# Masks of both halves laid by ScalarE, both shifts ahead of the scores, weights transposed in parts: a gated cross-attention block with eight experts

## Chip, cores and metric

The kernel runs on 1 core of one Trainium2 chip, as one launch. The metric is device time in microseconds (us), the median of several executions; lower is better.

## What is computed

Each of 64 batches holds 128 tokens of 128 channels (`x`) and 77 context rows (`ctx`). First comes cross-attention with 16 heads of 8 channels, the queries being the layer-normalised tokens, then a mixture of experts: one shared and one of eight routed feed-forward nets per token, with weights rounded to three levels.

```python
q = einsum('bqhd,ed->bqhe', layernorm(x), Wq); k = einsum('bkhd,ed->bkhe', ctx, Wk)
p = where(mask == 0, -1e20, einsum('bqhd,bkhd->bhqk', q, k)) / sqrt(8)
x = x + tanh(g_x) * (softmax(p) @ v @ Wo.T + bo)
h = layernorm(x) * gamma + beta
probs = softmax(h @ router_w.T); top = argmax(probs); gate = max(probs)
w -> round(clip(w / mean|w|, -1, 1)) * mean|w|      # every weight row, shared and routed
x = x + tanh(g_f) * (silu(h @ sw1.T) @ sw2.T + gate * silu(h @ ew1[top].T) @ ew2[top].T)
```

## The kernel before

The program is written out by hand for five engines; each runs its list in order and waits on semaphores. There are two stages: attention, a loop over `t = 0..64` (`B = 64` batches, later pieces of a batch lying in later steps), and the experts, 36 pairs of tiles of tokens sorted by expert. The change lies in the loop; of the second stage it moves one wait.

**One step of the loop.** The 16 heads stand as four groups of four; group g has rows 32g to 32g+31 of TensorE's array. `scores(t, u)` (L1242) makes the scores of two groups (half `u`) in PSUM banks 0 and 1, on top of a mask that was put there first. VectorE's `take_max(t, u)` (L655) takes the row maxima. GpSimd's `split_max(t)` (L481 to L487) splits them in three bf16 parts, `transpose_max(t)` (L1251, one step later) turns them, and ScalarE's `copy_max` (L1049) copies them to `moving`. `scores_of_pairs(t, u)` (L1260) makes the same scores once more, transposed, in banks 2 to 5; `shift(t, u)` (L1273) adds the negative maxima by six matmuls; ScalarE's `exps(t, u)` (L1060) takes the exponentials. `weigh(t)` makes the sums (L1287, bank 7) and the weighted values (L1301), VectorE's `normalise` divides (L664, L668), `project` (L1328) multiplies by the output weights one step after that, and `residual` adds.

`u = 1` and `u = 0` of the pairs are interleaved with the next step's scores, as they use the other rows of the array. TensorE's order in step t is: `scores(t,0)`, `scores_of_pairs(t-1,1)`, `transpose_max(t-1)`, `project(t-3)`, `misc(t)`, `shift(t-1,1)`, `put_mask(t,1)`, `scores(t,1)`, `scores_of_pairs(t-1,0)`, `shift(t-1,0)`, `logits_by_expert` (L1346, every fourth step), `weigh(t-2)`.

**Masks.** For the first half ScalarE writes the mask in both banks (`lay_mask`, L1054) as soon as the maxima of the half before are taken; for the second half TensorE does it with two matmuls against the identity (`put_mask`, L1228).

**Odd jobs.** Steps come in quads (`QB = 4`), j = t mod 4. `misc(t)` uses bank 6: keys projected (j = 0, L1222), tokens transposed (j = 1, L1211), context transposed (j = 2, L1217), h transposed for the router (j = 3, L1339). ScalarE copies the result out. The router's logits are made at j = 3 in bank 6, copied by ScalarE (`copy_lgT`, L1029) in the same step, and turned by `project` at j = 0 (L1359).

**Weights.** VectorE sums, thresholds and rounds the nine experts' weights in steps 11 to 47; ScalarE scales the second layer's (`scale_w2`, L1093). TensorE turns an expert's four blocks (L1366, L1368) in one go: at t = 49, 50, 53, 54, 57 between `put_mask` and `scores(t,1)` (`WT_LATE`), at t = 58, 60, 61, 62 in `misc` (`WT_EARLY`). Where `b + 2` is in `WT_LATE`, the values of batch b go to bank 7, which also has the sums, and `normalise` then waits for both.

**Tables.** In steps 59 to 63 VectorE works out which expert the first 24 tiles belong to (L753 to L787), between `take_max(t,1)` and `normalise(t-2)`.

**GpSimd** in step t: `expand_keys` (L411), at j = 0 the second part of `root` (six instructions of L501), `make_vm` (L467), at j = 3 the first part of `root` (four of L501), from t = 16 on one `store_rows` (L510, an indirect DMA), `add_bias` (L475), `split_max(t)`.

Of the kernel before, what the change touches and what calls it, by code (L numbers as in the profile page):

```python
# [13 lines left out]
P = 128  # L14
# [5 lines left out]
G = H // GH  # L20
# [3 lines left out]
CH = 3  # L24
# [36 lines left out]
MASK_BY_ACT = 3  # L61
# [14 lines left out]
def build(nc, A):  # L76
    ctx = ExitStack()
    with ctx:
# [150 lines left out]
        wvo_psum, quantised, wT_psum, wT_copied = (sem(x) for x in ("wvo_psum", "quantised", "wT_psum", "wT_copied"))  # L229
        top_ready, gexp_ready = sem("top_ready"), sem("gexp_ready")  # L230
# [40 lines left out]
        WT_LATE = {B - 15: 0, B - 14: 1, B - 11: 2, B - 10: 3, B - 7: 4}  # L271
        WT_EARLY = {B - 6: 5, B - 4: 6, B - 3: 7, B - 2: 8}
# [289 lines left out]
        def _(dve):  # L562
# [174 lines left out]
            def ternary_w1(e):  # L737
# [3 lines left out]
                step(ins)  # L741
# [71 lines left out]
            for t in range(B + 1):  # L813
# [172 lines left out]
        def _(act):  # L986
# [108 lines left out]
            for t in range(B + 1):  # L1095
                q, j = t // QB, t % QB
                if 1 <= t < B + 1:
                    copy_max(t - 1)
                if j == 0 and q + 1 < NQ:
# [493 lines left out]
```

## Time and profile before

| what | value |
|---|---|
| median of 3 runs | 516.6 us (516.02 to 517.87) |
| the profiled execution | 516.36 us |
| its span, first to last instruction | 514.6 us |
| mean granted TensorE clock | 0.994 |
| PE busy, PEld busy | 489.1 us (95%), 411.9 us (80%) |
| DVE, ACT, POOL busy | 403.5 (78%), 350.1 (68%), 371.1 us (72%) |
| chain of waits: PE, DVE, POOL | 70%, 16%, 5% |

The span is 1.8 us shorter than the execution's time; what lies around it is not in the trace. The profiled execution lies 0.24 us under the median. PE is TensorE's matmuls, PEld its weight loads, DVE VectorE, ACT ScalarE, POOL GpSimd. A busy share is a mean over the span; the rows further down are from single steps, since the steps of a quad differ. The loop's first transposed maxima are at 19.83 us and its last at 369.14 us.

### The profile page before, as it was taken

The page shows a single profiled execution, that of the slowest core. Times are in us where ns is not written, and L with a number is a line of the kernel's source. Part 1 is how long each engine was busy: PE and PEld are TensorE (multiplying, and loading weights), DVE is VectorE, ACT ScalarE, POOL GpSimd, SP SyncE. Part 2 cuts the span into 40 slices and gives each one's busy share as a digit, 9 for nine tenths or more (in the row PEclk, how much of TensorE's full clock was granted, in tenths as well). Part 3 has the DMA queues.
Part 4 walks back from the last instruction along what each step waited for, and adds up shares of the span by engine and source line. Part 5 has one row for each costly group of instructions (what it writes and reads, how often), then busy time and mean ns, then how long its engine had stood idle before and what let it go on. Part 6 is the DMA issues. An engine that isn't in the chain of part 4 may idle for free.

```text
span 514.6 us, 21075 instructions
## 1 busy us (share of the span) xinstructions
PE 489.1 (95%) x8056; PEld 411.9 (80%) x8056; DVE 403.5 (78%) x1049; ACT 350.1 (68%) x774; POOL 371.1 (72%) x828
## 2 busy tenths in 40 slices
PE   7999899999999999999999999999989889999995
PEld 3577687788877888788887787787879789999995
DVE  7777778978788788788887566688778888888884
ACT  3655576676766676776777667655588877777773
POOL 7467888778777777878778676776755657576766
PEclk9999999999999999999999999999989999999999
DMA  6855041021120212202022020200151223323210
GB/s 162 224 136 140 28 129 54 14 80 43 48 66 26 70 33 65 68 27 62 27 79 59 18 68 13 67 13 19 40 119 44 84 70 102 96 72 91 69 39 32
DMA packets 53426, 34.65 MB, mean 67 GB/s; under 512 B 6002, under 2 KB 50750, under 8 KB 53328
## 3 DMA queue, kind: packets, MB, share of 16 engines
q1 hardware_dynamic: 48432, 24.72, 18.0%
q0 software_dynamic: 4320, 8.53, 4.6%
q8 instruction: 66, 1.08, 0.9%
q14 instruction: 32, 0.26, 0.2%
q10 hardware_dynamic: 576, 0.05, 0.1%
HBM read 24.16 MB, written 9.59 MB: 66 GB/s over the span
## 4 chain that ended last, share of the span: by engine, by line
PE 70%; DVE 16%; POOL 5%; issue 4%; DMA 2%; ACT 2%; SPq 0%; POOLq 0%; ACTq 0%; DVEq 0%
PE PS L1260 7%; PE PS L1242 7%; PE PS L1273 7%; PE PS L1287 6%; PE PS L1509 6%; PE PS L1513 5%; PE PS L1301 5%; PE PS L1328 5%; PE PS L1494 4%; PE PS L1487 4%; DVE rinv L664 4%; PE PS L1228 3%; DVE nm L655 3%; PE PS L1476 1%; PE PS L1251 1%
## 5 line engine op out<-in xcount | busy, mean ns | idle before, releaser
L655 DVE TENSOR_REDUCE nm<-PS 128x8 f32<-128x616 f32 x128 | 102.1, 798 | 42.3 <-PE PS L1242 29.3
L1260 PE MATMUL PS<-xT,kbd 32*104 32x128 f32 x1536 | 115.8, 282 | 0.0
L1060 ACT ACTIVATE shared<-PS 104x768 f32<-104x768 f32 x128 | 103.6, 809 | 4.0 <-PE PS L1273 4.0
L1242 PE MATMUL PS<-kbd,xT 32*128 32x308 f32 x512 | 100.8, 469 | 2.7 <-ACT PS L1054 2.7
L546 POOL DMA_INDIRECT out<-res,tin x71 | 72.0, 1014 | 36.3 <-issue 32.4
L1260 PEld LDWEIGHTS PS<-xT,kbd 32*104 32x104 f32 x1536 | 89.1, 164 | 0.3 <-ACT shared L1060 0.2
L510 POOL DMA_INDIRECT rows<-X,pos_i x64 | 66.3, 1036 | 21.5 <-issue 8.6
L664 DVE RECIPROCAL rinv<-PS 128x128 f32<-128x128 f32 x64 | 61.3, 957 | 25.0 <-PE PS L1287 18.1
L1273 PE MATMUL PS<-moving,pairsel 128*104 128x128 bf16 x768 | 66.4, 222 | 0.0
L1273 PEld LDWEIGHTS PS<-moving,pairsel 128*104 128x104 bf16 x768 | 54.2, 126 | 12.1 <-issue 0.4
L1242 PEld LDWEIGHTS PS<-kbd,xT 32*128 32x128 f32 x512 | 38.4, 183 | 31.6 <-issue 31.6
L1287 PE MATMUL PS<-shared,own 104*32 104x128 f32 x1536 | 54.9, 276 | 0.0
L1054 ACT CAST PS<-maskneg 128x616 f32<-128x616 bf16 x61 | 41.3, 678 | 19.3 <-DVE nm L655 18.9
L1301 PE MATMUL PS<-shared,vm 104*32 104x128 f32 x1536 | 54.0, 273 | 0.0
L1509 PE MATMUL PS<-W2T,shared 128*128 128x128 f32 x284 | 46.1, 286 | 0.8 <-ACT shared L1155 0.8
L481 POOL CAST nm<-nm 128x16 bf16<-128x16 f32 x64 | 13.4, 210 | 45.7 <-DVE nm L655 45.7
L411 POOL TENSOR_TENSOR kbd<-kp,rowsel 128x308 f32<-128x308 f32 x64 | 44.8, 703 | 1.1 <-ACT kp L1043 0.5
L1049 ACT CAST moving<-PS 48x128 bf16<-48x128 f32 x64 | 16.6, 259 | 42.3 <-PE PS L1251 41.8
L1513 PE MATMUL PS<-W2T,shared 128*128 x284 | 43.8, 277 | 0.0
L1301 PEld LDWEIGHTS PS<-shared,vm 104*32 104x32 f32 x1536 | 42.5, 110 | 0.8
L1287 PEld LDWEIGHTS PS<-shared,own 104*32 104x32 f32 x1536 | 39.2, 109 | 3.8 <-issue 0.2
L1155 ACT ACTIVATE shared<-PS,wabs 128x128 f32<-128x128 f32 x142 | 40.7, 380 | 0.0
(223 smaller groups left out, 1062.4 us busy)
## 6 DMA issues: line engine op xcount, KB each, us to landing
ctxq<-in_ctx SPq DMA_DIRECT2D x32, 154.0 KB
tin<-rows SPq DMA_DIRECT2D x71, 66.0 KB, 1.9
X<-in_x SPq DMA_DIRECT2D x7, 512.0 KB, 6.6
ctxp<-in_ctx SPq DMA_DIRECT2D x16, 154.0 KB
ctxq<-in_ctx SPq DMA_DIRECT2D x16, 104.0 KB
ctxq<-in_ctx SPq DMA_DIRECT2D x16, 102.0 KB
out<-res,tin POOLq DMA_INDIRECT x71, 2.3
w2n<-in_ew SPq DMA_DIRECT2D x1, 1024.0 KB, 5.7
```

The costliest lines, as they stand in the source:

```text
L510: nc.gpsimd.indirect_dma_start(out=A["rows"][:, :], out_offset=row_of(pos_i[:, b:b + 1]), in_=X[:, b, :], in_offset=None).then_inc((sorted ...
L546: nc.gpsimd.indirect_dma_start(out=A["out"].rearrange("b q d -> (b q) d"), out_offset=row_of(tin[:, k, a, ROW - 1:ROW]), in_=res[:, k, a, ...
L655: nc.vector.tensor_reduce(nm[:, b % 2, 2 * u * GH:2 * (u + 1) * GH].rearrange("p (g i) -> p g i", g=2), PS[:, 0:2, 0:GK].rearrange("p g (i ...
L664: nc.vector.reciprocal(rinv[:], PS[:, bank_of_sums(b), P:2 * P]).then_inc(rinv_done, 1)
L1060: nc.scalar.activation(PT[:, b % 2, 2 * u:2 * u + 2, :], PS[0:CR, 2 + 2 * u:4 + 2 * u, 0:CH * P], ACT.Exp, scale=float(1.0 / np.sqrt(HD))) ...
L1242: ins = nc.tensor.matmul(PS[:, v, 0:GK].rearrange("p (i k) -> p i k", k=SK), xT[r, q % 2, j * P:(j + 1) * P], kbd[r, q % 2, j, :, 0:SK], s ...
L1260: nc.tensor.matmul(PS[0:CR, 2 + g, c * P:(c + 1) * P], kbd[r, q % 2, j].rearrange("p i k -> p (i k)")[:, c * CR:(c + 1) * CR], xT[r, q % 2 ...
L1273: ins = nc.tensor.matmul(PS[0:CR, 2 + g, c * P:(c + 1) * P], pairsel[:, g].rearrange("p i k -> p (i k)")[:, c * CR:(c + 1) * CR], moving[: ...
L1287: ins = nc.tensor.matmul(PS[g * GR:(g + 1) * GR, bank, P:2 * P], own[:, c, :], PT[:, b % 2, g, c * P:(c + 1) * P], start=c == 0, stop=c == ...
L1301: ins = nc.tensor.matmul(PS[g * GR:(g + 1) * GR, bank, 0:P], vm[:, b % 2, c, g, :], PT[:, b % 2, g, c * P:(c + 1) * P], start=c == 0, stop ...
L1509: nc.tensor.matmul(PS[:, bank, 2 * a * P:(2 * a + 1) * P], h1s[:, s, f, a * P:(a + 1) * P], W2T[:, E, f, :], start=f == 0, stop=f == FB - 1)
L1513: ins = nc.tensor.matmul(PS[:, bank, (2 * a + 1) * P:(2 * a + 2) * P], h1r[:, s, a, f], W2T[:, bass.ds(e, 1), f, :].squeeze(1), start=f == ...
```

## The change

1. `MASK_BY_ACT` goes from 3 to 2, and ScalarE lays the mask of both halves (`lay_mask(b, u)`) from step 2 on; TensorE's `put_mask` stays for steps 0 to 2 alone, as `put_first_mask` and `put_second_mask`.
2. `shift(t-1,0)` moves from behind `scores_of_pairs(t-1,0)` to right behind `shift(t-1,1)`. It now opens the accumulation of its two banks, and the pairs close it.
3. The weights' transposes: 16 single blocks of the first layer in `misc` of every even step from 26 to 56 (`W1_AT`), four blocks at 58, and four blocks of the second layer each at 60, 61, 62 and 64. `WT_LATE` with its use of bank 7 is gone. ScalarE's copies go the same way. There are 36 transposes before and after.
4. The router's logits go to bank 7; ScalarE copies them at the head of the next step (j = 0), once `normalise(t-3)` has taken its reciprocal, and `project` waits for that copy.
5. ScalarE's order: the copies of odd jobs go behind the mask of the second half and `exps(t-1,1)`; `make_xn` and `make_h` go behind `exps(t-1,0)`.
6. VectorE's tables go ahead of `take_max(t,1)` in their steps.

```diff
-MASK_BY_ACT = 3
+MASK_BY_ACT = 2
...
-        WT_LATE = {B - 15: 0, B - 14: 1, B - 11: 2, B - 10: 3, B - 7: 4}
-        WT_EARLY = {B - 6: 5, B - 4: 6, B - 3: 7, B - 2: 8}
+        W1_AT = {B - 38 + 2 * k: k for k in range(2 * E)}
+        LAST_W1_AT = B - 6
+        W2_AT = {B - 4: 1, B - 3: 3, B - 2: 5, B: 7}
...
-            return 7 if b + 2 in WT_LATE or b == B - 2 else 6
+            return 7 if b == B - 2 else 6
...
             def copy_lgT(q):
                 act.wait_ge(lgT_psum, q + 1)
-                nc.scalar.copy(lgT[:], PS[:, 6, 0:P]).then_inc(lgT_copied, 1)
+                act.wait_ge(rinv_done, QB * (q + 2) + 2)
+                nc.scalar.copy(lgT[:], PS[:, 7, 0:P]).then_inc(lgT_copied, 1)
...
             for t in range(B + 1):
                 q, j = t // QB, t % QB
+                if j == 0 and q >= 3:
+                    copy_lgT(q - 3)
                 if 1 <= t < B + 1:
                     copy_max(t - 1)
+                if MASK_BY_ACT <= t < B:
+                    lay_mask(t, 1)
...
-                if t in WT_EARLY:
-                    copy_wT(WT_EARLY[t])
-                if 1 <= t < B + 1:
-                    exps(t - 1, 1)
+                if t in WT_SLOTS:
+                    copy_wT(t)
+                if MASK_BY_ACT < t + 1 < B:
+                    lay_mask(t + 1, 0)
+                if 1 <= t < B:
+                    exps(t - 1, 0)
                 if t == 4:
                     make_xn(2, 0)
...
                 ins = nc.tensor.matmul(PS[:, bank, 2 * P:2 * P + D], oT[:], WVO[:], start=True, stop=True)
...
+                pe.wait_ge(o_ready, b)
+                pe.wait_ge(x1_done, b)
                 for j in range(QB):
-                    ins = nc.tensor.matmul(PS[j * GR:(j + 1) * GR, 6, 0:P], RWT[:], hq[:, j * P:(j + 1) * P],
+                    ins = nc.tensor.matmul(PS[j * GR:(j + 1) * GR, 7, 0:P], RWT[:], hq[:, j * P:(j + 1) * P],
...
                 misc(t)
                 if 1 <= t < B + 1:
                     shift(t - 1, 1)
-                if t < B:
-                    put_mask(t, 1)
-                if t in WT_LATE:
-                    misc_free(t)
-                    transpose_weights(WT_LATE[t])
+                    shift(t - 1, 0)
+                if t < MASK_BY_ACT:
+                    put_second_mask(t)
                 if t < B:
                     scores(t, 1)
...
-                if 1 <= t < B + 1:
-                    shift(t - 1, 0)
                 if t < B and t % QB == 3 and t >= 2 * QB:
                     logits_by_expert(t // QB - 2)
```

The order of TensorE before, in step 50 (j = 2), from the maxima's transposes to the values (L1312 to L1318 are the ranks of the router, which `project` makes at j = 2):

```order
L1251 MATMUL PS<-identb,nm 48x128
L1328 MATMUL PS<-WVO,oT 128x128
...
L1217 MATMUL PS<-ident,ctxp 128x77 x4
L1273 MATMUL PS<-moving,pairsel 104x128 x6
L1228 MATMUL PS<-maskneg,identb 128x308 x2
L1366 MATMUL PS<-ident,w1n 128x128 x2
L1368 MATMUL PS<-ident,w2n 128x128 x2
L1242 MATMUL PS<-kbd,xT 128x308 x2
L1260 MATMUL PS<-xT,kbd 104x128 x6
L1273 MATMUL PS<-moving,pairsel 104x128 x6
L1287 MATMUL PS<-shared,own 32x128 x12
L1301 MATMUL PS<-shared,vm 32x128 x12
```

The same step in the change (L1296 is `shift`, L1263 `scores`, L1281 the pairs, L1311 and L1323 `weigh`, L1389 a first-layer block):

```order
L1272 MATMUL PS<-identb,nm 48x128
L1352 MATMUL PS<-WVO,oT 128x128
...
L1389 MATMUL PS<-ident,w1n 128x128
L1229 MATMUL PS<-ident,ctxp 128x77 x4
L1296 MATMUL PS<-moving,pairsel 104x128 x12
L1263 MATMUL PS<-kbd,xT 128x308 x2
L1281 MATMUL PS<-xT,kbd 104x128 x6
L1311 MATMUL PS<-shared,own 32x128 x12
L1323 MATMUL PS<-shared,vm 32x128 x12
```

The two mask matmuls and the four blocks are gone from ahead of the scores, twelve shift matmuls stand there in place of six, none stands behind the pairs, and one weight block stands ahead of the context's.

The order of ScalarE before, in steps 47 (j = 3) and 48 (j = 0):

```order
L1049 CAST moving<-PS 48x128
L1024 ACTIVATE hq<-PS,beta,gamma 128x512
L1060 ACTIVATE shared<-PS 104x768
L999 ACTIVATE xn<-X,nmr,rstd 128x128 x2
L1029 COPY lgT<-PS 128x128
L1054 CAST PS<-maskneg 128x2x308
L1060 ACTIVATE shared<-PS 104x768
L1093 ACTIVATE w2n<-w2n,wabs 128x256
L1049 CAST moving<-PS 48x128
```

The same in the change (L1059 is `lay_mask`, L1065 `exps`, L1105 `scale_w2`, L1054 `copy_max`):

```order
L1054 CAST moving<-PS 48x128 [waits shifted,nmT_psum]
L1059 CAST PS<-maskneg 128x2x308 [waits max_ready]
L1028 ACTIVATE hq<-PS,beta,gamma 128x512 [waits hT_psum]
L1065 ACTIVATE shared<-PS 104x768 [waits sums_done,pv_done,shifted]
L1059 CAST PS<-maskneg 128x2x308 [waits max_ready]
L1065 ACTIVATE shared<-PS 104x768 [waits sums_done,pv_done,shifted]
L1003 ACTIVATE xn<-X,nmr,rstd 128x128 [waits xT_psum]
...
L1105 ACTIVATE w2n<-w2n,wabs 128x256 [waits quantised]
L1034 COPY lgT<-PS 128x128 [waits rinv_done,lgT_psum]
L1054 CAST moving<-PS 48x128 [waits shifted,nmT_psum]
```

A second mask stands in each step, and the logits' copy now stands last in the chain of exponentials, normalised tokens and scaled weights, right ahead of the next step's maxima. GpSimd's and SyncE's orders are the same in both kernels; VectorE's differs only in steps 59 to 63.

## Rows read from the trace of the kernel before

**Rows 1.** Part 1 of the page: busy time of each engine.
```profile
PE 489.1 (95%) x8056; PEld 411.9 (80%) x8056; DVE 403.5 (78%) x1049; ACT 350.1 (68%) x774; POOL 371.1 (72%) x828
```
**Rows 2.** Timeline of PE, start and length in us: maxima of steps 1, 45, 49, 61, 64.
```profile
19.83 0.24 PE L1251 MATMUL PS<-identb,nm 128*48 128x128 bf16 x1
...
259.00 0.24 PE L1251 MATMUL PS<-identb,nm 128*48 128x128 bf16 x1
...
280.63 0.24 PE L1251 MATMUL PS<-identb,nm 128*48 128x128 bf16 x1
...
351.50 0.24 PE L1251 MATMUL PS<-identb,nm 128*48 128x128 bf16 x1
...
369.14 0.24 PE L1251 MATMUL PS<-identb,nm 128*48 128x128 bf16 x1
```
**Rows 3.** Timeline of PE, steps 46 and 47.
```profile
265.92 0.53 PE L1242 MATMUL PS<-kbd,xT 32*128 32x308 f32 x2
...
266.76 0.54 PE L1273 MATMUL PS<-moving,pairsel 128*104 128x128 bf16 x6
267.23 0.86 PE L1287 MATMUL PS<-shared,own 104*32 104x128 f32 x24
...
268.68 0.53 PE L1242 MATMUL PS<-kbd,xT 32*128 32x308 f32 x2
...
270.61 0.50 PE L1273 MATMUL PS<-moving,pairsel 128*104 128x128 bf16 x6
270.95 0.42 PE L1228 MATMUL PS<-maskneg,identb 128*128 128x308 bf16 x2
271.30 0.53 PE L1242 MATMUL PS<-kbd,xT 32*128 32x308 f32 x2
```
**Rows 4.** Timelines of PE, DVE and ACT: scores, maximum, mask, scores; steps 50, 3, 4.
```profile
289.38 0.53 PE L1242 MATMUL PS<-kbd,xT 32*128 32x308 f32 x2
...
290.22 0.80 DVE L655 TENSOR_REDUCE nm<-PS 128x8 f32<-128x616 f32 x1 [1.03 <-PE PS L1242]
...
291.05 0.68 ACT L1054 CAST PS<-maskneg 128x616 f32<-128x616 bf16 x1 [0.81 <-DVE nm L655]
...
32.84 0.68 ACT L1054 CAST PS<-maskneg 128x616 f32<-128x616 bf16 x1 [1.79 <-DVE nm L655]
...
33.66 0.53 PE L1242 MATMUL PS<-kbd,xT 32*128 32x308 f32 x2 [0.44 <-ACT PS L1054]
```
**Rows 5.** Timeline of POOL: the splits of steps 46 and 48.
```profile
267.70 0.20 POOL L481 CAST nm<-nm 128x16 bf16<-128x16 f32 x1 [1.19 <-DVE nm L655]
...
279.51 0.20 POOL L481 CAST nm<-nm 128x16 bf16<-128x16 f32 x1
```
**Rows 6.** Timelines of PE and DVE, steps 50 and 51: weights, reciprocal, projection.
```profile
288.80 0.44 PE L1366 MATMUL PS<-ident,w1n 128*128 128x128 f32 x2
...
292.38 0.96 DVE L664 RECIPROCAL rinv<-PS 128x128 f32<-128x128 f32 x1 [1.04 <-PE PS L1301]
...
293.72 0.49 PE L1328 MATMUL PS<-WVO,oT 128*128 128x128 f32 x2 [0.49 <-DVE oT L668]
```
**Rows 7.** Timelines of DVE and PE, steps 60 and 61: tables, then the projection.
```profile
349.68 0.23 DVE L749 TENSOR_TENSOR passed<-lower,full 128x64 f32<-128x64 f32 x1
...
351.20 0.18 DVE L767 TENSOR_SCALAR tile_e<-tile_f 128x24 int32<-128x24 f32 x1
...
352.75 0.49 PE L1328 MATMUL PS<-WVO,oT 128*128 128x128 f32 x2 [1.00 <-DVE oT L668]
```
**Rows 8.** Timeline of PE: the first tile of the second stage.
```profile
374.29 0.41 PE L1476 MATMUL PS<-ident,xh 128*128 128x128 f32 x2 [1.21 <-DVE xh L809]
```
**Rows 9.** Timeline of ACT, step 47: tokens, logits' copy, exponentials.
```profile
272.18 0.88 ACT L999 ACTIVATE xn<-X,nmr,rstd 128x128 f32<-128x128 f32 x2
273.11 0.27 ACT L1029 COPY lgT<-PS 128x128 f32<-128x128 f32 x1
...
273.88 0.81 ACT L1060 ACTIVATE shared<-PS 104x768 f32<-104x768 f32 x1
```

More of the change, by code:

```diff
@@ L840, in _ @@
                     sum_w1(SUMS_AT[t])
+                if t == B - 5:
+                    early_tiles()
+                if t == B - 4:
+                    early_sums()
+                    experts_of(0, EARLY, full_to)
+                if t == B - 3:
+                    rows_passed(EARLY, gap)
+                    early_rows()
+                if t == B - 2:
+                    count_done()
+                if t == B - 1:
+                    rest_bases()
                 batches, quads = STATS.get(t, (None, None))
@@ L1222, in project_keys, with put_first_mask, put_second_mask @@
                 nc.tensor.matmul(PS[:, 6, 0:QB * SK], MT[:], ctxT[:], start=True, stop=True).then_inc(kp_psum, 1)
-            def put_mask(b, u):
-                ge(pe, max_ready, 2 * b + u)
+            def put_first_mask(b):
+                ge(pe, max_ready, 2 * b)
+                for v in range(2):
+                    for g in range(G):
+                        nc.tensor.matmul(PS[g * GR:(g + 1) * GR, v, 0:GK], identb[:, g * GR:(g + 1) * GR],
+                                         maskneg[:].rearrange("p i k -> p (i k)"), start=True, stop=False,
+                                         tile_position=(0, g * GR), skip_group_check=True)
+            def put_second_mask(b):
+                pe.wait_ge(max_ready, 2 * b + 1)
                 for v in range(2):
@@ L1356, in logits, with transpose_w1, transpose_w2, transpose_weights @@
             def logits(q, bank=7):
-                pe.wait_ge(lgT_copied, q + 1)
                 return nc.tensor.transpose(PS[:, bank, LG:LG + P], lgT[:], ident[:])
-            def transpose_weights(e, bank=6):
-                if e == 0:
-                    pe.wait_ge(w2_scaled, NE)
-                for f in range(FB):
-                    nc.tensor.transpose(PS[:, bank, f * P:(f + 1) * P], w1n[:, e, f, :], ident[:])
-                for f in range(FB):
-                    ins = nc.tensor.transpose(PS[:, bank, F + f * P:F + (f + 1) * P], w2n[:, e, f * P:(f + 1) * P], ident[:])
+            def transpose_w1(e, f, at):
+                pe.wait_ge(w1_ternary, e + 1)
+                return nc.tensor.transpose(PS[:, 6, at * P:(at + 1) * P], w1n[:, e, f, :], ident[:])
+            def transpose_w2(e, at):
+                for f in range(FB):
+                    ins = nc.tensor.transpose(PS[:, 6, (at + f) * P:(at + f + 1) * P], w2n[:, e, f * P:(f + 1) * P], ident[:])
+                return ins
+            def transpose_weights(t):
+                if t in W1_AT:
+                    ins = transpose_w1(W1_AT[t] // FB, W1_AT[t] % FB, 3)
+                elif t == LAST_W1_AT:
+                    pe.wait_ge(w2_scaled, NE)
+                    for f in range(FB):
+                        transpose_w1(E, f, f)
+                    ins = transpose_w2(0, FB)
+                else:
+                    transpose_w2(W2_AT[t], 0)
+                    ins = transpose_w2(W2_AT[t] + 1, FB)
                 ins.then_inc(wT_psum, 1)
@@ L1464, in _ @@
                     weigh(t - 2)
+                if t + 1 <= MASK_BY_ACT:
+                    put_first_mask(t + 1)
             def load_experts(first_tile, n):
```

83 lines of the change are left out of this document (39 added, 44 removed).

## The prediction

> **What bounds the kernel now.** I began with the busy times of the engines [rows 1]: PE has 95% of the span, so it seems that each matmul taken off PE is time won. The timelines of the single steps say otherwise.
>
> First the pace. T(t) is the start of the maxima's transpose in step t. T(45) to T(49) is 21.63 us [rows 2], one quad of the loop in its quiet part. From T(1) to T(49) the mean quad is 260.80 / 12 = 21.73; from T(49) to T(61) it is 70.87 / 3 = 23.62; the last three steps, T(61) to T(64), take 17.64 [rows 2].
>
> Then GpSimd in a quad. From the split of step 46 to that of step 48 it takes 11.81 us [rows 5]. The first of them waited for the maximum; the second shows no wait, and nor did anything on GpSimd between them but the 0.5 us ahead of one indirect DMA and the 0.16 ahead of the other. So in the steps j = 3 and j = 0, with `root`'s ten small operations, **GpSimd is the bound**, at 72% of the span. From the second split to T(49) another 1.12 passes [rows 2, 5], in which the split is finished that PE then transposes. Of 21.63 us, 12.93 belong to GpSimd, and nothing in the change touches its list. The other 8.70 run from T(45) to the split of step 46 [rows 2, 5], through steps j = 1 and j = 2, and there PE and the masks decide.
>
> Last the mask's chain. Scores to maximum is 0.84, maximum to ScalarE's mask 0.83; where PE truly waited for that mask, its scores began 0.82 after the mask had [rows 4]. That is 2.49 from the scores of one half to those of the next, whatever PE does.
>
> **The change, part by part.**
>
> *First half (scores u = 1 to the next scores u = 0).* It took PE 2.76, and the shift in it 0.47 [rows 3]. Without the shift PE is through in 2.29, but the mask comes after 2.49. So the half falls by 0.27, not by 0.47, and 0.20 turns into a wait for ScalarE. Only at j = 3, where the logits stand between, does PE need it all.
>
> *Second half.* From the shift to the scores it was 0.34 for six shift matmuls and 0.35 for the two of the mask [rows 3]. Now it is two shifts. The first costs 0.34. The second is followed by fp32 matmuls, as the old one behind the pairs was: 0.47 [rows 3]. Bounds are 0.34 and 0.47; I take 0.47, the row with the same kind of successor. The half is 0.81 for 0.69: +0.12 (-0.01 at the other bound). ScalarE's new mask needs 2.49 from the scores u = 0, and PE is busy longer there, so it is covered; if VectorE is late with the maximum, that shows as a wait of these scores.
>
> *Maximum.* The split of step 46 came 1.78 after the scores [rows 3, 5]; by the chain it is 0.84 + 0.83 = 1.67 at best: -0.10, as nothing stands before it on VectorE that is not there now.
>
> *A quad* holds, outside GpSimd's 12.93, two second halves, one first half and one such maximum: 8.70 + 0.24 - 0.27 - 0.10 = 8.57, so 21.50. What PE saves at j = 3 and j = 0 it waits for GpSimd.
>
> At this place a rule speaks for another sum. The Trainium skill, Perfetto Trace Analysis, section Identifying the Most-Contended Engine, takes the engine with the highest occupancy as the bound, PE by its weight loads, and calls occupancy a fair measure for GpSimd. PEld has 80% here and GpSimd 72%, so by that page PE's relief counts in full, 62 steps x 0.35 = 21.7, and the time would be near 494.7. The split's row, with no wait before it, disagrees, and I go by the row.
>
> *First-layer blocks.* Four blocks took 0.58 ahead of the scores of step 50 [rows 4, 6], so one is 0.15. From step 26 on one lies in `misc` at j = 2, in the 8.57: quad 21.65. The one at j = 0 lies beside GpSimd. ScalarE's copies of 128 columns go ahead of a mask that waits for its maximum anyway; without that cover each would cost under 0.27, the time of the logits' copy of the same size [rows 9].
>
> *Steps 1 to 49:* 6 x 21.50 + 6 x 21.65 = 258.9 for 260.80: **-1.9**.
>
> *Steps 49 to 61.* Here the old kernel pays for its weights in two ways: 0.58 ahead of the scores, and, since values and sums share bank 7, a reciprocal that waits 1.04 for the values, after which PE stands 0.49 before the projection [rows 6]. Both go. Two quads at 21.65. The third has four blocks at step 58 in place of four smaller transposes (0.3 more) and the tables. Those held the reciprocal in step 60: six instructions from 349.68 to 351.38, and PE waited 1.00 at the next projection [rows 7]. Ahead of the maximum they hold the mask's chain instead, where VectorE has some idle time: between 0 and 1.00, I take 0.3, as GpSimd covers part at j = 3 and j = 0. The third is 22.1. 2 x 21.65 + 22.1 = 65.4 for 70.87: **-5.5**.
>
> *Steps 61 to 64.* A fourth of a quad is 5.4; there are no more keys to expand on GpSimd, so 5.3 each, 15.9 for 17.64: **-1.7**.
>
> *After.* The last blocks stand in step 64, on PE's path to the second stage: **+0.6**. PE's first tile came after 1.21 of waiting [rows 8], put down to a normalised tile, but the tile's list of experts is read on PE just ahead of it; I count that wait as it is. The rest of the stage is not touched and moves as a whole.
>
> Steps 0 to 2 get eight mask matmuls of 32 columns for two of 128; four of them use different columns of the array, as the sums do. Nothing counted, under 0.5 in the range.
>
> Sum: 516.36 - 1.9 - 5.5 - 1.7 + 0.6 = **507.9 us**, against the profiled execution, which is 0.24 under the median.
>
> **Rivals.**
>
> *A. GpSimd has room* (0.12). If its 11.81 shrinks when PE no longer competes, or the splits start earlier than I think, PE and the mask's chain set every step: 0.15 less in each of four, 0.20 more at j = 3, so 21.63 - 0.80 = 20.83 a quad. That is 0.67 to 0.8 under the forecast, over 15 quads some 10.5: 497.4. For it: PE's 95% [rows 1]. Against it: no wait in the 11.81 [rows 5]. By the skill's rule named above the time is lower still.
>
> *B. Only the weights' part is won* (0.20). ScalarE has 41 us more to do (a mask of 0.68 [rows 4] in 61 steps); if its queue delays masks or maxima by a little everywhere, the loop's 1.9 goes and up to 0.3 a quad is added over 12 quads: 509.8 to 513.4. Against it: ACT's 68% [rows 1].
>
> *C. ScalarE's new order stops the projection* (0.06), slower than before. At j = 0 the projection now waits for the logits' copy, which stands behind mask, exponentials and tokens. From the scores u = 1 of j = 3 that is 1.67 + 0.68 + 0.81 + 0.88 + 0.27 = 4.31 at most [rows 4, 9]; PE would be there at 4.34 - 0.49 - 0.27 = 3.58 [rows 4, 6]. Up to 0.7 of waiting in 13 quads, over 0.5 more with `scale_w2` in three. Beside GpSimd's bound that is covered: PE needs some 0.7 less than GpSimd in these two steps. It decides from the point at which it exceeds that cover; if it comes on top, and the maxima's copy behind it loses as much again, 13 x 1.3 = 17 us are lost and the weights' gain does not make up for it: 518 to 525.
>
> *D. The change does not do what it says.* The order shows that it does: masks and blocks are gone from PE's steps.
>
> **How the numbers follow.** The forecast has 0.62. Its own range is 504 to 510.5: down by 0.25 a quad if the second shift costs 0.34 (15 quads, 3.9), up by the tables (0.7) and small waits (2). The range is 502 to 513: it takes in most of B and the lower bounds together, and leaves out A and C, 0.18. About 0.3%, 1.55 us, is what a measurement of this kernel can tell from no change. Faster by more (under 515.0): forecast, A, B nearly whole: 0.89. Same: 0.05, a bad B. Slower: 0.06, C.
>
> **What the new profile would show.** Right: GpSimd's splits of j = 2 and j = 0 stay 11.8 apart without a wait; a quad is 21.4 to 21.7 up to step 57, with no break at 49; PE now waits for the mask before scores u = 0 at j = 1 and j = 2, by about 0.2, and for the split at the transposes of the maxima; the reciprocals wait for sums alone; the projection's waits at 50, 51 and 61 are gone; shift to scores is 0.8. PE's busy time falls by some 20 us, the span by half of that. Wrong: GpSimd waits inside its two steps (A); the mask waits for ScalarE's queue and not for the maximum (B); projections at j = 0 wait for ScalarE by over 0.7 (C); or the second stage starts at another distance from T(64), which would mean that I misread what it waits for.

## The result and the profile after

The changed kernel takes 519.12 us (median of 20 runs, 515.79 to 523.03); the kernel before took 516.65 beside it (516.02 to 518.4). The ratio is 1.0043, 95% interval 1.0022 to 1.0064: slower by 0.4%, where 507.9 and a range of 502 to 513 were forecast. The profiled execution is 519.0, its span 517.3.

Busy times (part 1 of the page), the answer to [rows 1]:

```profile
PE 471.5 (91%) x7950; PEld 406.0 (78%) x7950; DVE 404.4 (78%) x1049; ACT 383.9 (74%) x840; POOL 372.4 (72%) x828
```

PE lost 17.6 us of work and ScalarE got 33.8 more; the span grew by 2.7. By the Trainium skill, Perfetto Trace Analysis, section Identifying the Most-Contended Engine, the engine with the highest occupancy is the one to relieve; the estimate of 494.7 that the prediction worked out by that rule lies 24 us under this trace.

The maxima's transposes of steps 1, 45, 49, 61 and 64 on PE (start and length in us), beside [rows 2]:

```profile
19.85 0.24 PE L1272 MATMUL PS<-identb,nm 128*48 128x128 bf16 x1
...
262.53 0.24 PE L1272 MATMUL PS<-identb,nm 128*48 128x128 bf16 x1
...
284.87 0.24 PE L1272 MATMUL PS<-identb,nm 128*48 128x128 bf16 x1
...
351.63 0.30 PE L1272 MATMUL PS<-identb,nm 128*48 128x128 bf16 x1
...
369.36 0.24 PE L1272 MATMUL PS<-identb,nm 128*48 128x128 bf16 x1
```

| stretch (us) | before | forecast | after |
|---|---|---|---|
| T(1) to T(49) | 260.80 | 258.9 | 265.02 |
| T(49) to T(61) | 70.87 | 65.4 | 66.76 |
| T(61) to T(64) | 17.64 | 15.9 | 17.73 |
| T(64) to the span's end | 145.46 | 146.1 | 147.94 |

Three places carry the loss.

**Step 48, and with it every j = 0.** ScalarE's list, and the projection on PE:

```profile
278.18 0.87 ACT L1003 ACTIVATE xn<-X,nmr,rstd 128x128 f32<-128x128 f32 x2
278.94 0.50 ACT L1105 ACTIVATE w2n<-w2n,wabs 128x256 f32<-128x256 f32 x1
279.34 0.25 ACT L1034 COPY lgT<-PS 128x128 f32<-128x128 f32 x1
...
278.80 0.24 PE L1272 MATMUL PS<-identb,nm 128*48 128x128 bf16 x1 [0.20 <-POOL nm L490]
279.74 0.46 PE L1352 MATMUL PS<-WVO,oT 128*128 128x128 f32 x2 [0.70 <-ACT lgT L1034]
```

The copy of the logits comes behind exponentials, tokens and `scale_w2`. PE waits 0.70 for it with its transposes of maxima done. GpSimd's splits of steps 46 and 48 are as far apart as in [rows 5], 11.81, again with no wait before the second:

```profile
271.47 0.20 POOL L484 CAST nm<-nm 128x16 bf16<-128x16 f32 x1 [0.94 <-DVE nm L658]
...
283.28 0.21 POOL L484 CAST nm<-nm 128x16 bf16<-128x16 f32 x1
```

So the quad from T(45) to T(49) is 8.94 + 11.81 + 1.59 = 22.34, where the forecast had 8.72 + 11.81 + 1.12. GpSimd's stretch is as it was, but it does not cover PE's wait: PE comes 0.47 late after the second split, and 0.22 is lost in steps j = 1 and j = 2. Without `scale_w2` (steps 28, 32, 36) the same wait is 0.38 to 0.39.

**Step 60.** VectorE's tables, the maximum behind them, and PE:

```profile
346.12 0.20 DVE L753 TENSOR_TENSOR passed<-lower,full 128x64 f32<-128x64 f32 x1
...
348.42 0.80 DVE L658 TENSOR_REDUCE nm<-PS 128x8 f32<-128x616 f32 x1
...
345.99 0.53 PE L1263 MATMUL PS<-kbd,xT 32*128 32x308 f32 x2
...
350.07 0.88 PE L1263 MATMUL PS<-kbd,xT 32*128 32x308 f32 x2 [1.72 <-ACT PS L1059]
```

The maximum begins 2.43 after its scores, not 0.84 [rows 4], and the next scores wait 1.72 for the mask. They then take 0.88 for 0.53. The stretches show why (the figure after POOL's busy time is the granted clock):

```profile
344.00:350.00 6.00, 4.17 (x84) 3.62 (x84) 5.29 (x14) 2.91 (x6) 4.82 (x14) 1.00 0.03 11
350.00:357.00 7.00, 6.93 (x71) 6.14 (x75) 3.76 (x11) 2.89 (x6) 2.33 (x5) 0.51 0.04 12
```

After the wait PE ran for 7 us at the lower of its two levels (1.2 for 2.4 GHz). Steps 60 and 61 take 7.44 and 7.18.

**The second stage.** SyncE's first load of a tile, VectorE and PE, the answer to [rows 8]:

```profile
371.10 4.94 SPq L353 DMA_DIRECT2D tin<-rows  x8
...
373.58 0.60 DVE L813 TENSOR_SCALAR xh<-tin 128x128 f32<-128x128 f32 x2 [1.67 <-DMA tin<-rows]
375.70 0.61 DVE L813 TENSOR_SCALAR xh<-tin 128x128 f32<-128x128 f32 x2 [1.52 <-DMA tin<-rows]
376.22 0.95 DVE L667 RECIPROCAL rinv<-PS 128x128 f32<-128x128 f32 x1
...
374.88 0.41 PE L1512 MATMUL PS<-ident,xh 128*128 128x128 f32 x2 [1.36 <-DVE xh L813]
377.55 0.49 PE L1352 MATMUL PS<-WVO,oT 128*128 128x128 f32 x2 [0.82 <-DVE oT L671]
```

VectorE waits 1.67 and 1.52 for tiles that are not yet there, and a reciprocal that PE needs stands behind them. The load was issued 4.64 after the store of rows 47 on GpSimd (366.46); before, it was 3.64 (365.76 to 369.40). The DMA queues from 1 to 2 us after that store's start (packets, MB, share of 16 engines):

```profile
q0 software_dynamic: 30, 0.06, 18.5%
q8 instruction: 1, 0.02, 5.9%
```

A packet of instructions moves among the store's 32 packets, and two of these come in the next us; before, it came one us later, when all 32 were through.

The late tile is not all of it. PE's last matmuls, and on GpSimd the first of the last 13 stores of the output and the last one, before and then after:

```profile
508.39 0.61 PE L1513 MATMUL PS<-W2T,shared 128*128 x4
495.56 0.98 POOL L546 DMA_INDIRECT out<-res,tin  x1 [2.66 <-issue]
511.69 0.98 POOL L546 DMA_INDIRECT out<-res,tin  x1 [0.30 <-issue]
...
509.88 0.61 PE L1549 MATMUL PS<-W2T,shared 128*128 x4
498.44 1.28 POOL L549 DMA_INDIRECT out<-res,tin  x1 [3.57 <-DVE res L932]
514.35 0.98 POOL L549 DMA_INDIRECT out<-res,tin  x1 [0.30 <-issue]
```

Counted from T(64), PE ends 1.27 later than before (141.13 for 139.86), but the last store starts 2.44 later (144.99 for 142.55). In the changed kernel the last 13 stores stand back to back, 0.30 apart, and the first of them starts at 129.08 for 126.42. Why it starts so much later is not shown.

### The profile page after: what moved, and what is told of

Read it like the earlier page. It is cut to its first block, busy times and chain, and to the rows that moved or that the text cites. A ratio compares the mean times of both kernels' runs of the same rounds, so it can differ in the third digit from the quotient of the medians.

```text
span 517.3 us, 20969 instructions
## 1 busy us (share of the span) xinstructions
PE 471.5 (91%) x7950; PEld 406.0 (78%) x7950; DVE 404.4 (78%) x1049; ACT 383.9 (74%) x840; POOL 372.4 (72%) x828
## 4 chain that ended last, share of the span: by engine, by line
PE 56%; DVE 18%; issue 10%; POOL 7%; ACT 6%; DMA 2%; SPq 0%; POOLq 0%; ACTq 0%; DVEq 0%
PE PS L1263 6%; PE PS L1296 6%; DVE nm L658 6%; PE PS L1281 6%; PE PS L1545 5%; PE PS L1549 5%; PE PS L1352 5%; PE PS L1530 4%; PE PS L1523 4%; PE PS L1311 3%; PE PS L1323 3%; DVE rinv L667 2%; ACT PS L1059 2%; PE PS L1223 2%; ACT shared L1065 2%
## 5 line engine op out<-in xcount | busy, mean ns | idle before, releaser
L1059 ACT CAST PS<-maskneg 128x616 f32<-128x616 bf16 x123 | 83.2, 676 | 54.5 <-DVE nm L658 51.8
L1281 PE MATMUL PS<-xT,kbd 32*104 32x128 f32 x1536 | 117.2, 284 | 0.0
L1065 ACT ACTIVATE shared<-PS 104x768 f32<-104x768 f32 x128 | 103.3, 807 | 17.7 <-PE PS L1296 16.1
L1263 PE MATMUL PS<-kbd,xT 32*128 32x308 f32 x512 | 102.0, 472 | 11.8 <-ACT PS L1059 8.4
L1281 PEld LDWEIGHTS PS<-xT,kbd 32*104 32x104 f32 x1536 | 90.2, 166 | 0.3 <-issue 0.2
L1263 PEld LDWEIGHTS PS<-kbd,xT 32*128 32x128 f32 x512 | 40.3, 185 | 32.1 <-issue 27.0
L1311 PE MATMUL PS<-shared,own 104*32 104x128 f32 x1536 | 55.1, 277 | 0.0
L1296 PE MATMUL PS<-moving,pairsel 128*104 128x128 bf16 x768 | 54.2, 221 | 0.0
L1323 PE MATMUL PS<-shared,vm 104*32 104x128 f32 x1536 | 53.7, 273 | 0.0
L1296 PEld LDWEIGHTS PS<-moving,pairsel 128*104 128x104 bf16 x768 | 50.8, 128 | 3.5 <-issue 0.4
L1311 PEld LDWEIGHTS PS<-shared,own 104*32 104x32 f32 x1536 | 39.4, 110 | 7.1 <-issue 0.4
L1323 PEld LDWEIGHTS PS<-shared,vm 104*32 104x32 f32 x1536 | 43.2, 110 | 0.0
L1164 ACT ACTIVATE shared<-PS,wabs 128x256 f32<-128x256 f32 (+1 forms) x72 | 33.3, 476 | 9.5 <-PE PS L1530 5.1
```

The source lines that it names most:

```text
L1059: nc.scalar.copy(PS[:, 0:2, 0:GK], maskneg[:].rearrange("p i k -> p (i k)").unsqueeze(1).broadcast_to([P, 2, GK])).then_inc(mask_laid, 1)
L1065: nc.scalar.activation(PT[:, b % 2, 2 * u:2 * u + 2, :], PS[0:CR, 2 + 2 * u:4 + 2 * u, 0:CH * P], ACT.Exp, scale=float(1.0 / np.sqrt(HD))) ...
L1263: ins = nc.tensor.matmul(PS[:, v, 0:GK].rearrange("p (i k) -> p i k", k=SK), xT[r, q % 2, j * P:(j + 1) * P], kbd[r, q % 2, j, :, 0:SK], s ...
L1281: ins = nc.tensor.matmul(PS[0:CR, 2 + g, c * P:(c + 1) * P], kbd[r, q % 2, j].rearrange("p i k -> p (i k)")[:, c * CR:(c + 1) * CR], xT[r, ...
L1296: ins = nc.tensor.matmul(PS[0:CR, 2 + g, c * P:(c + 1) * P], pairsel[:, g].rearrange("p i k -> p (i k)")[:, c * CR:(c + 1) * CR], moving[: ...
L1311: ins = nc.tensor.matmul(PS[g * GR:(g + 1) * GR, bank, P:2 * P], own[:, c, :], PT[:, b % 2, g, c * P:(c + 1) * P], start=c == 0, stop=c == ...
```

## The experiments

All were timed in five rounds beside the kernel before. Ratios are to that kernel.

**1. Tables back** behind the second maximum, as before the change:

```diff
-                if t == B - 5:
-                    early_tiles()
...
                 if t < B:
                     take_max(t, 1)
...
                 if t == 1:
                     keep_wvo()
+                if t == B - 5:
+                    early_tiles()
...
```

> The changed kernel with one part undone: the tables of steps 59 to 63 stand again behind the second maximum on VectorE. Theory (they hold the first maximum of step 60, so the mask comes late, PE waits 1.72 and then runs at half clock for 6.8 us, where no clock fell in the kernel before): steps 60 and 61, 7.44 and 7.18 us now, fall to 5.5 to 6.3 each, the half-clock stretch at 350 us is gone, and the time falls by 2 to 3.5 us, to 515.5 to 517. Rival 1 (the wait only goes back to the projection of step 61, where it was 1.00, and the clock falls there): T(60) to T(62) stays over 13.5 and the time falls by less than 1. Rival 2 (the second stage is set by the arrival of its first tile and not by PE): the steps get shorter and the wait ahead of the second stage gets longer by as much; the time is the same.

518.63 (1.0029, 1.0001 to 1.0057). Steps 60 and 61 fell to 5.72 and 6.10, and no clock fell there; PE waited 1.00 at the projection as in [rows 7]. T(1) to T(64) is 1.9 shorter, and the rest took 149.4 for 147.9. The theory holds for the steps; for the time rival 2 holds in its effect. The tile's load came 5.28 after its store, and PE ended 0.55 later after T(64) than in the changed kernel; the other 0.9 lies in the output's stores.

**2. The weights' part alone**, in the kernel before:

```diff
-                if b - 1 in WT_LATE or b - 1 in WT_EARLY:
-                    pe.wait_ge(wT_copied, WT_LATE.get(b - 1, WT_EARLY.get(b - 1)) + 1)
+                if b in WT_SLOTS:
+                    transpose_weights(b)
...
-            return 7 if b + 2 in WT_LATE or b == B - 2 else 6
+            return 7 if b == B - 2 else 6
```

> The kernel before with one part of the change alone: the weights are transposed in blocks in misc and the values always have bank 6; masks, shifts and tables as before. Theory (each part of the forecast is its own term): the quads from step 49 to step 57, 23.8 us each before, fall to 21.7 to 21.9, steps 1 to 49 stay at 260.8 within 1, and the time falls by 4 to 6 us, to 510.5 to 512.5, which beats both kernels. Rival (one copy of 128 columns on ScalarE in every second step costs the loop from step 26 on, as in the changed kernel its quads of steps 25 to 36 take 22.06): steps 1 to 49 get 2 to 3 us longer and the time is 513 to 516. Rival 2 (the first tile's arrival takes the gain back): the loop is 5 shorter, the second stage begins 2 to 3 later after T(64), time 513 to 515.

512.7 (0.9919, 0.9889 to 0.9949). T(49) to T(61) fell to 65.27, by 5.60, as forecast; T(1) to T(49) rose by 1.15, 0.14 to 0.23 a quad from step 25 on. From T(45) to T(49) PE has no wait over 0.09, here or in the kernel before, so the blocks show: step 46 takes 5.41 for 5.30. Rival 1 has its effect at about half its size, but not its cause: no wait of PE in these steps is put down to a copy of ScalarE's. From T(64) on it takes 145.8, 0.3 more than before, where the forecast had 0.6 for the blocks of step 64.

**3. ScalarE's order mended**, in the changed kernel:

```diff
-                if j == 0 and q >= 3:
-                    copy_lgT(q - 3)
...
+                if t - 1 in TERNARY_2_AT:
+                    scale_w2(TERNARY_2_AT[t - 1])
                 if MASK_BY_ACT < t + 1 < B:
                     lay_mask(t + 1, 0)
                 if 1 <= t < B:
                     exps(t - 1, 0)
+                if j == 3 and q >= 2:
+                    copy_lgT(q - 2)
                 if t == 4:
                     make_xn(2, 0)
```

> The changed kernel with two operations of ScalarE moved forward: scale_w2 ahead of the mask for the next step's first half, and the logits' copy from the head of step j = 0 to the end of step j = 3, ahead of the normalised tokens. Theory (the projection at j = 0 waits for the logits' copy behind these): the wait of 0.92 ahead of the projection at steps 40, 44 and 48 and of 0.62 at steps 28 to 36 goes, these steps fall from 6.05 to under 5.6, the quads of steps 37 to 49 from 22.3 to 21.7 to 22.0, and the time by 2 to 4 us, to 515 to 517. Rival (GpSimd's j = 3 and j = 0 bound these steps anyway, the wait is only where the slack shows): the waits move to the split, quads stay at 22.2 to 22.4, time within 1 us of 519.1.

513.53 (0.9939, 0.9914 to 0.9964), so 5.6 under the changed kernel. PE at T(45), T(47), T(48) and T(49), the projection of step 48 and GpSimd's splits of steps 46 and 48, beside the rows of step 48 above:

```profile
258.83 0.24 PE L1272 MATMUL PS<-identb,nm 128*48 128x128 bf16 x1 [0.19 <-POOL nm L490]
...
267.54 0.20 POOL L484 CAST nm<-nm 128x16 bf16<-128x16 f32 x1 [0.94 <-DVE nm L658]
...
269.18 0.24 PE L1272 MATMUL PS<-identb,nm 128*48 128x128 bf16 x1
...
274.87 0.24 PE L1272 MATMUL PS<-identb,nm 128*48 128x128 bf16 x1 [0.19 <-POOL nm L490]
275.03 0.49 PE L1352 MATMUL PS<-WVO,oT 128*128 128x128 f32 x2
...
279.34 0.20 POOL L484 CAST nm<-nm 128x16 bf16<-128x16 f32 x1
...
280.45 0.24 PE L1272 MATMUL PS<-identb,nm 128*48 128x128 bf16 x1 [0.18 <-POOL nm L490]
```

No wait is left before the projection (it was 0.38 to 0.39 and 0.69 to 0.70; the expectation's 0.62 and 0.92 are more than the rows of the projection have). The quads from 37 to 49 take 21.68, 21.61 and 21.62 for 22.30, 22.34 and 22.34: 8.71 + 11.80 + 1.11 in the last, each term as forecast. T(1) to T(49) is 261.10, 3.92 less than in the changed kernel. By the medians this is the largest cause.

**4. The logits' copy alone**, `scale_w2` left last (the first and last hunk above without the middle one):

> The changed kernel with the logits' copy alone moved, from the head of step j = 0 to the end of step j = 3 ahead of the normalised tokens; scale_w2 stays last in its step. Theory (two causes add up in step j = 0: the copy's place costs every quad, scale_w2 of 1.2 us only those of steps 40 to 48): quads of steps 17 to 37 fall as with both moved (21.6 to 21.8), those of steps 37 to 49 keep part of their loss and take 21.9 to 22.3; the time is 514 to 516. Rival (the copy's place is all of it): quads 37 to 49 are 21.65 as well, time 513.5. Rival 2 (scale_w2 is all of it): nothing falls before step 37, time 517 to 518.

515.13 (0.9941, 0.9913 to 0.997). Quads 37 to 49: 21.67, 21.60, 21.62. My expectation of two causes missed: the copy's place is all of it, as the rival had it; `scale_w2` of 0.50 only lengthened what stood ahead of the copy. That the median is 1.6 above run 3 the intervals do not separate from scatter; in the profiled run the clock fell near 57, 145, 347 and 371 us.

**5. Masks of the second halves back on PE**, order mended as in 3:

```diff
-                if MASK_BY_ACT <= t < B:
-                    lay_mask(t, 1)
...
-                if t < MASK_BY_ACT:
+                if t < B:
                     put_second_mask(t)
```

> The changed kernel with ScalarE's new order (scale_w2, logits' copy) and the masks of the second halves put back on PE as two matmuls (0.35) ahead of those scores, for all steps; ScalarE then lays those of the first halves alone, 0.68 a step less for it. Theory (at j = 1 and j = 2 PE and the mask's chain decide, so PE's 0.35 counts there, and at j = 3 and j = 0 GpSimd covers it): quads in steps 17 to 49 take 0.5 to 0.8 more than the 21.65 of the order alone, some 6 to 11 us over the loop: 519.5 to 524. Rival (ScalarE's 0.68 a step is as much in the way as PE's 0.35, so that moving the masks wins nothing): quads are within 0.2, time 512 to 516.

524.2 (1.0128, 1.009 to 1.0165). T(45), the splits of 46 and 48, and T(49):

```profile
267.22 0.24 PE L1271 MATMUL PS<-identb,nm 128*48 128x128 bf16 x1
...
276.64 0.20 POOL L484 CAST nm<-nm 128x16 bf16<-128x16 f32 x1 [1.20 <-DVE nm L658]
...
288.50 0.21 POOL L484 CAST nm<-nm 128x16 bf16<-128x16 f32 x1
...
289.62 0.24 PE L1271 MATMUL PS<-identb,nm 128*48 128x128 bf16 x1
```

9.42 + 11.86 + 1.12 = 22.40. The first term is 0.71 over experiment 3, which fits two masks of 0.35 [rows 3] at j = 1 and j = 2; those at j = 3 and j = 0 add only 0.07 to the other two terms, as GpSimd's stretch hides them.

**6. GpSimd relieved**, order mended as in 3; the addition of the bias bo is left out of the output:

```diff
-                nc.gpsimd.tensor_tensor(X[:, b, 0:D], X[:, b, 0:D], bo[:], ALU.add).then_inc(bias_added, 1)
+                pool.sem_inc(bias_added, 1)
```

> The changed kernel with ScalarE's new order (scale_w2, logits' copy) and without GpSimd's addition of the bias bo to the projected rows, so that GpSimd has 0.43 to 0.47 less in each step; the output lacks that bias. Theory (GpSimd bounds the steps j = 3 and j = 0 and nothing else): splits of j = 2 and j = 0 come 0.6 to 0.9 closer (from 11.3 or so), each quad falls by 0.5 to 0.9, most of it in steps j = 3 and j = 0, over 15 quads 8 to 13 us: 500.5 to 505.5. Rival (PE and the mask's chain have become the bound everywhere now that ScalarE's order is mended): quads fall by less than 0.3, time 509 to 513.

505.85 (0.9785, 0.9752 to 0.9818). The same four rows, with T(47) and T(48) between:

```profile
255.27 0.24 PE L1272 MATMUL PS<-identb,nm 128*48 128x128 bf16 x1
...
264.18 0.19 POOL L484 CAST nm<-nm 128x16 bf16<-128x16 f32 x1 [1.63 <-DVE nm L658]
...
265.81 0.24 PE L1272 MATMUL PS<-identb,nm 128*48 128x128 bf16 x1
...
271.24 0.24 PE L1272 MATMUL PS<-identb,nm 128*48 128x128 bf16 x1
...
275.12 0.21 POOL L484 CAST nm<-nm 128x16 bf16<-128x16 f32 x1
...
276.57 0.24 PE L1272 MATMUL PS<-identb,nm 128*48 128x128 bf16 x1
```

8.91 + 10.94 + 1.45 = 21.30. GpSimd's stretch fell by 0.86, two additions of 0.43, and 0.54 of it came back in the other two terms: GpSimd is the bound, and PE and the masks lie 0.32 a quad behind it. The expected 0.5 to 0.9 a quad was too much; the time fell by 7.7 against run 3, 3.8 of it in steps 1 to 49 by the profiles. Step by step, run 3 takes 5.69 and 5.58 in steps 47 and 48, and run 6 takes 5.43 and 5.33: PE's room beside GpSimd is about a quarter of a us in each, and one step's room is of no use to a wait in the other.

**7. Reciprocal of step 62 ahead of the tiles** in the changed kernel's step 64:

```diff
+                if 2 <= t < B + 2:
+                    normalise(t - 2)
                 if t == B:
                     normalise_tile(0, 0)
                     normalise_tile(0, 1)
-                if 2 <= t < B + 2:
-                    normalise(t - 2)
```

> The changed kernel with normalise(62) ahead of the first two tiles' normalisation on VectorE in step 64. Theory (VectorE takes its list in order, so the projections of steps 62 and 63 wait behind tiles whose data come late): PE's wait of 0.82 ahead of the late projection goes, and the time falls by 0.5 to 2 us. Rival (the tile's arrival alone sets the second stage, whatever stands beside it): the second stage begins at the same distance, about 147.9 from T(64) to the end, and the time is the same within 0.5.

521.35 (1.0061, 1.0029 to 1.0092): nothing gained. PE now waited 2.08 for the first tile, and the clock fell from 374 on. The theory missed, and from T(64) to the end it takes 151.35, not the rival's 147.9: the wait changes its place, and more is lost behind it.

**8. Tables spread** over five steps, order as in 3:

```diff
                 if t == B - 4:
                     early_sums()
+                if t == B - 3:
                     experts_of(0, EARLY, full_to)
-                if t == B - 3:
+                if t == B - 2:
                     rows_passed(EARLY, gap)
                     early_rows()
-                if t == B - 2:
-                    count_done()
                 if t == B - 1:
+                    count_done()
                     rest_bases()
```

> The changed kernel with the new order of ScalarE of the run before (scale_w2 and the logits' copy ahead of mask and tokens) and with the tables cut finer ahead of the second maxima: early_tiles at step 59, early_sums at 60, experts_of at 61, rows_passed and early_rows at 62, count_done and rest_bases at 63. Theory (what stands ahead of the second maximum costs only what exceeds VectorE's idle time there, 0.63 at step 60 and 1.16 at step 61, and the 1.72 of waiting with the half clock behind it comes from the 1.6 that stood at step 60): step 60 falls from 6.94 to 5.5 to 5.7, step 61 from 6.38 to 5.5 to 5.9, no half clock at 344 to 350, T(64) is 1.5 to 2.5 earlier and the time is 510 to 512.5, the best so far. Rival 1 (steps 60 and 61 hang on the larger transposes of W2 and not on the tables): both stay over 6.2, time as with the new order alone, 513 to 514. Rival 2 (the tables at 62 and 63 cost there what they no longer cost at 60): steps 62 and 63 rise from 5.32 and 5.23 by 0.5 each, time 512.5 to 513.5.

512.5 (0.9917, 0.9887 to 0.9947). At step 60 three operations are left ahead of the maximum, which begins 1.13 after its scores; PE waits 0.42:

```profile
343.32 0.53 PE L1263 MATMUL PS<-kbd,xT 32*128 32x308 f32 x2
...
344.45 0.80 DVE L658 TENSOR_REDUCE nm<-PS 128x8 f32<-128x616 f32 x1
...
346.11 0.53 PE L1263 MATMUL PS<-kbd,xT 32*128 32x308 f32 x2 [0.42 <-ACT PS L1059]
```

Steps 60 and 61: 5.62 and 5.09, no fall of the clock there, T(49) to T(64) 80.49 for a forecast of 81.3. Steps 62 and 63 rose by 0.2 each to 5.53 and 5.41, less than rival 2 had. The profiled run lost 1.6 at step 24 instead, see the last section.

**9. Store of rows 47 ahead of root** in step 63, on top of 8:

```diff
-                if j == 3 and q >= 1:
+                if j == 3 and 1 <= q < NQ - 1:
                     root(q - 1, 0)
                 if q >= 4:
                     store_rows(b - 4 * QB)
+                if b == B - 1:
+                    root(q - 1, 0)
```

> The kernel with the new order of ScalarE and the spread tables, and in step 63 on GpSimd the store of rows 47 issued ahead of four operations of root instead of behind them (2.4 us earlier). Theory (the second stage begins when its first tile arrives, and SyncE issues that tile's load 4.6 to 4.7 after that store's issue, 3.6 in the kernel before, where no instruction fetch fell among the store's packets): the load is issued 1.5 to 2.5 us earlier against T(64), at or before T(64), VectorE's waits of 1.7 and 1.3 for the tiles fall under 0.5, the stretch from T(64) to the end, 147.4 to 148.5 now, falls by 0.8 to 2 and the time to 510.5 to 512. Rival (the tile waits for something else, the tables at step 62 or the lists): the load is issued as late as before and the time is the same within 0.5.

510.22 (0.9878, 0.985 to 0.9905). Store, load and first tile:

```profile
355.96 1.03 POOL L513 DMA_INDIRECT rows<-X,pos_i  x1
...
359.57 6.46 SPq L353 DMA_DIRECT2D tin<-rows  x11
...
363.54 1.11 DVE L815 TENSOR_SCALAR xh<-tin 128x128 f32<-128x128 f32 x4
```

The load is issued 1.50 ahead of T(64) (361.07), not 1.74 behind it; VectorE waits for no tile, and PE's wait of 1.29 ahead of the first is put down to its own issuing. From T(64) to the end it takes 146.8 for run 8's 147.5, a little less of a gain than the 0.8 to 2 expected.

**10. Tokens of step 4 ahead of the mask**, on top of 9 (`make_xn(2, 0)` moved up before `lay_mask(t + 1, 0)`):

> As the run before (store of rows 47 ahead of root), and the normalised tokens of step 4 stand again ahead of the first-half mask on ScalarE, as in the kernel before. Theory (step 5, 5.99 for 5.23, waits for these tokens, which the change put behind mask and exponentials): step 5 falls to 5.2 to 5.5 and the time by 0.4 to 0.8 against the run before. Rival (the mask is then late by as much as the tokens were): step 4 rises by what step 5 loses, no difference.

509.86 (0.986, 0.9836 to 0.9885). Step 5: 5.22 for 5.99, and step 4 unchanged. The medians differ by 0.36, less than the intervals; the profiled run lost 0.46 in step 8 at half clock.

**11. Weights, spread tables and early store**, masks and shifts as before the change (2 with the hunks of 8 and 9):

> The kernel before with the weights' part of the change, the tables spread over steps 59 to 63 ahead of the second maxima, and the store of rows 47 ahead of root; masks and shifts as in the kernel before. Theory (weights, tables and tile are terms of their own, and the masks on ScalarE win next to nothing): against the weights alone, 512.7, steps 60 and 61 (5.71 and 6.31) lose 0.6 to 1.2 together and the second stage up to 0.5: 511 to 512.3, equal to the run with the new masks. Rival (with the masks on PE the tables ahead of the maxima hold PE longer, as the mask matmuls wait for the maximum too): steps 60 and 61 gain nothing, 512.5 to 513.5.

511.44 (0.9888, 0.9863 to 0.9913). Steps 60 and 61: 5.51 and 5.23. Nearly all of the gain is had without the masks on ScalarE. What these, the shifts and the mended order are worth shows in the quads from 41 to 49: 21.78 and 21.77 here, 21.64 in run 9, so 0.13 to 0.14 a quad, near the forecast's 8.70 to 8.57. From T(64) on it takes 146.0, no less than run 2's 145.8, though the tile's load is issued some 2 us earlier against T(64): there the tile was not what PE hung on.

**12. Thresholds split** over steps 23 and 24, on top of 9:

```diff
+                if t == THRESHOLDS_AT:
+                    thresholds()
+                if t == THRESHOLDS_AT + 1:
+                    halves(wabs2, half2, nhalf2)
+                    scale_tanh()
                 batches, quads = STATS.get(t, (None, None))
...
                 if t == THRESHOLDS_AT:
-                    thresholds()
+                    halves(wabs, half, nhalf)
```

> As the first run of this group (store of rows 47 ahead of root), with the thresholds' seven operations of step 23, which stood together (1.95 us) ahead of a reciprocal, split: two ahead of the second maximum of step 23, two where they were, three ahead of the second maximum of step 24. Theory (VectorE's serial work ahead of a reciprocal goes onto PE's projection, 1.12 of waiting in step 24, and after that wait the granted clock fell to half in some executions, 1.6 us more): step 24 falls from 6.38 (7.99 where the clock fell) to 5.6 to 5.8, no half clock there, and the runs scatter less; time 0.6 to 1.2 under the first run of this group. Rival (the wait goes to step 23 or 25): the quad from 21 to 25 stays at 22.3 or more and the time is the same.

509.78 (0.9854, 0.9831 to 0.9877). Step 24 fell from 6.38 to 5.60. With 9 and 10 it is the best of all, over 1.1% under the kernel before and more under the changed one; against 9 the gain in the median is within the scatter.

## Why the prediction was wrong

- **GpSimd's bound: right.** 11.81 stands in both kernels, and shrinks by what is taken out of it (6). In the kernel before PE had no room there either (2), so it was a bound that the two nearly shared. **The mask's chain, the second half at 0.8, the blocks of W1: right.** With ScalarE's order mended, the quads from 37 to 49 have the forecast's 21.65 to 0.04, and PE waits 0.18 for the mask at j = 1 and j = 2, where about 0.2 was forecast. That the masks belong off PE once both shifts stand there shows in 5.
- **The step that failed most: ScalarE's order (rival C), given 0.06 because "PE needs some 0.7 less than GpSimd in these two steps".** That slack was mis-sized: run 6 shows 0.32 a quad, and step 48, in which the wait falls, has 0.25. The wait itself was priced high (0.7, and 1.2 with `scale_w2`; it was 0.38 and 0.70). Of the 0.70 some 0.2 is hidden: step 48 takes 6.07, 0.49 over run 3. But PE, now late there, no longer pauses for GpSimd, and then j = 1 and j = 2 go no faster than in run 6 (a first term of 8.94, 8.91 there, 8.71 in run 3). So 0.72 of a quad is lost all the same. I had priced the rival as all or nothing, 17 us, not as a part that comes on top of the gains. That 519.12 lies in its 518 to 525 is chance: the order cost 3.9 of the 6.1 missed on steps 1 to 49, and the other places the rest.
- **Steps 1 to 25, forecast at -1.4, were +1.4;** with the order mended +0.4 to +0.6. I took the quiet quad for all of them. Step 5 alone lost 0.76, as its tokens had moved behind mask and exponentials (10); that move stands in the diff, and I did not price it.
- **Tables, taken as 0.3 of at most 1.0.** With the half clock behind the wait they cost 3.9 on steps 60 and 61 of the profiled execution (14.62, and 10.71 in run 8); in run 3 the two take 13.32 behind the same wait of 1.72, and in run 6, where the wait is 1.29 and no clock fell, 11.33. My upper bound was the wait at another place; the right price was the operations' sum, 2.3 from the first to the maximum, less VectorE's idle time ahead of that maximum, 0.63 in run 1: 1.7, and the maximum did begin 1.59 later. With them spread, T(49) to T(64) comes out 0.8 under the forecast.
- **The second stage "moves as a whole": wrong by 1.9.** [rows 8] said that a tile is awaited, and I counted it as fixed against PE. The tile hangs on a store of GpSimd's (9 moved its load), and the stage's end on the output's stores, which the prediction did not treat: PE ended 1.27 later after T(64), for the 0.6 of the forecast, and the last store another 1.2 later. That the instruction packet makes the store late is read, not isolated: in the seven traces where it moves among the store's packets (the changed kernel, runs 1, 3, 4, 5, 7, 8) the load comes 4.5 to 5.3 after the store, in the other seven 3.6 to 3.8. In run 9 the stage still takes 146.83, 0.8 over the forecast, though PE ends 140.02 after T(64), 0.16 later than before. The rest lies in the output's stores: the first of the last 13 starts 128.45 after T(64), and what holds it stays open.
- **Weights: right** (2), with about 1 us given back in steps 25 to 49, which the forecast had as 0.15 a quad.

## What to carry to other kernels

A wait counts as hidden only up to the slack that its engine has beside the bound in the step where the wait falls, and that slack must be measured before a gain rests on it: here 0.25 in the step, 0.3 in the quad, where 0.7 was assumed. When an engine's list is reordered, price each operation that has moved back, and look who waits for it; the shares of busy time did not show this one, as ScalarE had only 74%. Work that goes ahead of a critical operation costs what exceeds the idle time just there, so it can be cut to fit.

## What the runs showed of the hardware

Apart from the end of each kernel, the granted clock fell to half for some 3 to 7 us in some executions and not in others. Most falls came during or soon after waits of PE of 1.0 to 2.9 us; in the kernel before (382 us), in run 6 (369 us), run 7 (385 us) and run 12 (17 and 376 us) only waits under 0.7 stood right ahead. Runs 3 and 8 have the same wait at the projection of step 24, 1.12; in run 8 the matmul after it took 0.69 for 0.46, the clock stood at 0.50, and the step took 7.99 for 6.38:

```profile
145.67 0.69 PE L1352 MATMUL PS<-WVO,oT 128*128 128x128 f32 x2 [1.12 <-ACT lgT L1034]
...
146.00:148.00 2.00, 2.00 (x11) 1.52 (x11) 1.31 (x5) 1.02 (x3) 1.68 (x4) 0.50 0.00 0
```

and the same in run 3:

```profile
145.20 0.46 PE L1352 MATMUL PS<-WVO,oT 128*128 128x128 f32 x2 [1.12 <-ACT lgT L1034]
...
146.00:148.00 2.00, 2.00 (x42) 1.76 (x44) 1.19 (x4) 1.66 (x3) 1.74 (x4) 1.00 0.04 11
```

What decides whether it falls stays open. The scatter of a kernel's runs (7.2 us for the changed one) is in part such falls, by the mean granted clock of each execution: in run 7 the three at 0.990 took 518.1 to 518.4 and those at 0.977 and 0.969 took 525.3 and 526.5; in the changed kernel the four at 0.982 to 0.985 took 520.7 to 523.0, but the five fastest had 0.988 or 0.989 and two at 0.994 and 0.995 took 519.1 and 517.9. The end differs too: from the last matmul to the last instruction the traces have 5.6 to 8.0 us.
